# Local attention with half-precision parts, scores in both orientations, and an unrolled program six tiles deep

**Profile.** How to read it: one execution, slowest core, us unless ns; L and a number is a source line. 1 busy time by engine, 2 the same in 40 slices (tenths; PEclk the granted TensorE clock), 3 DMA queues, 4 the chain that set the end, 5 groups by cost and what they waited for, 6 DMA issues and landing times. The chain is left out here.

```text
span 4929.6 us, 90860 instructions
## 1 busy us (share of the span) xinstructions
PE 4274.3 (87%) x33700; PEld 2602.8 (53%) x33700; DVE 3429.7 (70%) x5931; ACT 2727.7 (55%) x4562; POOL 1024.5 (21%) x860
## 2 busy tenths in 40 slices
PE   7999997599987889996967899999999999745995
PEld 4888886477764567774644233232333333433664
DVE  4677777666655466664568688999998977466444
ACT  3566665466643356663423367677778777302552
POOL 1000001444431044442024000000000000212554
PEclk9999999899988999997989699999999999856998
DMA  1000001000001000001006200000000000102443
GB/s 55 1 1 1 1 1 36 7 15 15 17 17 35 1 11 15 15 17 47 0 13 144 35 12 10 4 10 3 10 4 3 10 11 6 46 30 88 98 98 93
DMA packets 174350, 127.84 MB, mean 26 GB/s; under 512 B 99569, under 2 KB 166085, under 8 KB 174021
## 3 DMA queue, kind: packets, MB, share of 16 engines
q1 hardware_dynamic: 135476, 73.11, 6.3%
q0 software_dynamic: 13440, 20.98, 2.3%
q10 hardware_dynamic: 25136, 29.64, 1.9%
HBM read 72.70 MB, written 33.55 MB: 22 GB/s over the span
## 5 line engine op out<-in xcount | busy, mean ns | idle before, releaser
L1940 DVE TENSOR_REDUCE s_tops<-ps 128x2 f32<-128x1024 f32 (+3 forms) x1152 | 1261.5, 1132 | 199.1 <-PE ps L1830 140.6
L1909 ACT ACTIVATE s_weights<-ps 128x1024 f32<-128x1024 f32 (+3 forms) x1152 | 1094.4, 953 | 394.1 <-PE ps L1842 204.3
L1861 PE MATMUL ps<-s_weights,v_flat 128*32 128x256 f32 (+1 forms) x8704 | 692.0, 390 | 6.8 <-ACT s_o_t L1915 5.9
L1826 PE MATMUL ps<-keys,s_q 48*128 48x512 f16 (+3 forms) x2304 | 436.7, 376 | 47.7 <-DMA s_q<-qk_parts 22.3
L1842 PE MATMUL ps<-s_q,keys 50*128 50x512 f16 (+3 forms) x2304 | 434.3, 374 | 31.5 <-DVE s_tops L1940 14.1
L948 ACT ACTIVATE la_scores<-la_scores,la_bias,la_qscale 128x256 f32<-128x256 f32 x512 | 302.9, 592 | 256.8 <-DVE la_bias L1022 254.3
L426 PE MATMUL ps<-a_qt,a_kt 128*128 128x256 f16 x3072 | 375.0, 273 | 3.8 <-POOL s_ones L410 3.8
L1842 PEld LDWEIGHTS ps<-s_q,keys 50*128 50x128 f16 x2304 | 111.8, 93 | 495.7 <-issue 291.7
L426 PEld LDWEIGHTS ps<-a_qt,a_kt 128*128 128x128 f16 x3072 | 300.7, 98 | 40.2 <-POOL s_ones L410 4.2
L1976 POOL CAST s_shift<-s_minus_top 128x16 f16<-128x16 f32 x32 | 6.3, 197 | 1493.3 <-DVE s_minus_top L1947 1493.3
L799 PE MATMUL ps<-la_wqkv,la_yt 128*128 128x512 f16 x1152 | 285.7, 386 | 19.3 <-DVE la_yt L1061 19.3
(11 more groups left out here) (338 smaller groups left out, 7623.8 us busy)
## 6 DMA issues: line engine op xcount, KB each, us to landing
ex_w_whole<-in_L_ffn_w_dram ACTq DMA_DIRECT2D x16, 1024.0 KB, 7.3
qk_parts<-a_parts SPq DMA_DIRECT2D x64, 128.0 KB, 2.4
keys<-qk_parts SPq DMA_DIRECT2D x48, 128.0 KB, 5.6
s_q<-qk_parts SPq DMA_DIRECT2D x48, 128.0 KB, 4.4
wqkv<-in_L_ffn_wqkv_dram SPq DMA_DIRECT2D x3, 1536.0 KB, 6.2
x<-in_x_dram SPq DMA_DIRECT2D x4, 1024.0 KB
a_table<-in_rope_dram POOLq DMA_DIRECT2D x8, 512.0 KB, 5.1
heads_out<-s_o_now SPq DMA_DIRECT2D x32, 128.0 KB, 1.9
```

The costliest lines, as they stand in the source:

```text
L1826: mm = pe.matmul(m.ps[:, bank, 0:width], b.q[rows(half, KEY_PARTS * L1_DH), place % 2, pair, t * P:(t + 1) * P], m.keys[rows(half, KEY_PAR ...
L1861: mm = pe.matmul(m.ps[h * QUAD:(h + 1) * QUAD, OUT, begin:end], m.v_flat[:, first:first + QUAD], weights[:, a % 2, h, begin:end], start=(k ...
L1909: act.activation(weights[:, a % 2, 2 * pair:2 * pair + 2, skip:CHUNK], m.ps[:, bank:end + 1, skip:CHUNK], ACT.Exp).then_inc(s["exp"], 1)
L1940: dve.tensor_reduce(tops[:, u % 2, :, i % 2, t, c], m.ps[:, bank:end + 1, 0:width], AX.X, ALU.max).then_inc(s["max"], 1)
```

**Old kernel.**

| what | value |
|---|---|
| time, median of 3 | 4928.44 us |
| the profiled execution's own time | 4931.27 us |
| its span in the trace | 4929.6 us |
| TensorE matmul busy, whole span | 4274.3 us (87%) |
| VectorE busy, whole span | 3429.7 us (70%) |
| ScalarE busy, whole span | 2727.7 us (55%) |
| GpSimd busy, whole span | 1024.5 us (21%) |
| first and last matmul of weights with v (L854) | 935.7 and 2292.7 us |
| same line: matmuls recorded | 2048, 32 in each of 64 tiles |

**Reference program.**

```python
def local_attention(q, k, v):
    bq = q.reshape(b, h, w, WINDOW, d) * QK_SCALE
    bk = k.reshape(b, h, w, WINDOW, d)
    bv = v.reshape(b, h, w, WINDOW, d)
    bk, bv = (look_around(bk), look_around(bv))   # the window before, then the own one
    sim = jnp.einsum('bhwid,bhwjd->bhwij', bq, bk)
    mask = (i < j) | (i > j + WINDOW) | (j == -1)
    sim = jnp.where(mask, -jnp.finfo(sim.dtype).max, sim)
    attn = jax.nn.softmax(sim, axis=-1)
    return jnp.einsum('bhwij,bhwjd->bhwid', attn, bv)
...
    h = shift_token(x)
    q, k, v = jnp.split(h @ wqkv, 3, axis=-1)
    q = l2norm(q) * qs
    k = l2norm(k) * ksc
    q, k = rotary_xpos(q, k)
    o = local_attention(q, k, v)
    x = x + o @ wo
```

**Modification.** q and k are divided by their norms on GpSimd, split into half-precision high and low parts, and turned by transfers, as y is. The scores are made twice, each time from three half-precision products: once with the queries on the partitions, from which VectorE takes the maxima, and once with the keys on the partitions. The negated maxima are turned by a transfer, written as a row into a band of masks by further transfers, and added to the second scores by a matmul with constants. ScalarE then takes the exponentials straight from PSUM, 1024 columns at a time, and the weights need no turning. The product with v gives heads by tokens, and a product with ones gives the sums in the same layout, from which VectorE takes reciprocals of 128 x 256 elements. The rotary table is rescaled in each tile by powers of two. The loop of two steps is replaced by 41 unrolled ones, with y turned six tiles ahead. The diff, cut to its core (removed lines mostly left out):

```diff
--- before.py
+++ after.py
@@ -43,6 +43,8 @@
+QK_GAIN = 16.0
+SOFTEN = QK_SCALE / QK_GAIN ** 2
...
+                sp.dma_start(m.rebase[:, :], f["rebase"]).then_inc(s["table_in"], 16)
+                sp.wait_ge(s["table_in"], 32)
...
+                for slot in range(2):
+                    pool.tensor_copy(m.band[:, slot, :, :, :], band[:, :, :].unsqueeze(1).broadcast_to([P, HEADS, 2, P]))
...
+    RING, SLOTS, EDGE = 6, 3, 16
+    Q_BANK, K_BANK, V_BANK, FOUND, SCORE, OUT = 0, 1, 2, 3, 5, 7
...
+    weights = m.w_all[:, :].rearrange("p (s r h g b q) -> p s r h g b q", s=2, r=ROUNDS, h=2, g=2, b=2)
...
+            for i in range(-7, TILES + 2):
+                step(i)
...
+                def turn_shift(w):
+                    sp.wait_ge(s["shift"], w + 1)
+                    sp.dma_start_transpose(shift_t[:, w % 2, :], shift[:, w % 2, :]).then_inc(s["shift_t"], 16)
+                def turn_k(w):
+                    sp.wait_ge(s["low"], w + 1)
+                    after(sp, s["score"], ROUNDS * (w - SLOTS + 1))
+                    after(sp, s["k_before"], w - SLOTS + 1)
+                    sp.dma_start_transpose(kt[:, w % SLOTS, :, :, 1, :].rearrange("p a g t -> p (a g) t"),
+                                           parts[:, w % 2, 1, :, :].rearrange("p a e -> p (a e)")).then_inc(k_in[w % 2], 16)
+                def turn_q(w):
+                    sp.dma_start_transpose(qt[:, w % SLOTS, :, :, 0, :].rearrange("p a g t -> p (a g) t"),
+                                           parts[:, w % 2, 0, :, :].rearrange("p a e -> p (a e)")).then_inc(q_in[w % 2], 16)
+                def place_shift(w):
+                    sp.wait_ge(s["shift_t"], 16 * (w + 1))
+                    after(sp, s["score"], ROUNDS * (w - 1))
+                    for b in range(2):
+                        if exists(w - b):
+                            sp.dma_start(m.band[0:1, (w - b) % 2, :, b, :], shift_t[0:HEADS, w % 2, :]).then_inc(rows_in[w % 2], 16)
+                def turn_y(w):
+                    sp.wait_ge(s["y_low"], w + 1)
+                    after(sp, s["v_mm"], w - RING + 2)
+                    if w % RING == RING - 1:
+                        after(sp, s["edge"], w // RING)
+                    at = EDGE + w % RING * P
+                    sp.dma_start_transpose(yt[:, :, :, at:at + P].rearrange("p a k t -> p (a k) t"),
+                                           y_parts[:, w % 2, :, :].rearrange("p a d -> p (a d)")).then_inc(y_in[w % 2], 16)
...
+                def normalise(w):
+                    pool.wait_ge(s["rnorm"], w + 1)
+                    pool.wait_ge(s["added"], w + 1)
+                    whole = straight[:, w % 2, :].rearrange("p (h d) -> p h d", d=DH)
+                    pool.tensor_tensor(whole, whole, rnorm[:, :].unsqueeze(2).broadcast_to([P, 2 * HEADS, DH]), ALU.mult).then_inc(s["qk"], 1)
+                def low_o(w):
+                    pool.wait_ge(s["ot_high"], w + 1)
+                    pool.tensor_tensor(ot[:, 1, :, :].rearrange("p g t -> p (g t)"), o[:, :, :].rearrange("p r t -> p (r t)"),
+                                       ot[:, 0, :, :].rearrange("p g t -> p (g t)"), ALU.subtract).then_inc(s["ot_low"], 1)
...
+                def norms(w):
+                    pool.wait_ge(s["ss"], w + 1)
                     pool.tensor_tensor(rnorm[:, :], ss[:, :], m.minus_half[:, 0:2 * HEADS], ALU.pow).then_inc(s["rnorm"], 1)
...
+                def find(w, r):
+                    if r == 0:
+                        landed(pe, q_in, w)
+                        landed(pe, k_in, w)
+                        after(pe, s["k_before"], w)
+                    after(pe, s["top"], ROUNDS * w + r)
+                    first = 0 if w else 1
+                    for g in range(2):
+                        for i, (own, key) in enumerate(TERMS):
+                            for h in range(2):
+                                mm = pe.matmul(m.ps[:, FOUND + h, g * 2 * P + first * P:(g + 1) * 2 * P],
+                                               qt[rows(h), w % SLOTS, own, 2 * r + g, 0, :],
+                                               kt[rows(h), w % SLOTS, key, 2 * r + g, first:2, :].rearrange("p b k -> p (b k)"),
+                                               start=(i == 0), stop=(i == len(TERMS) - 1), skip_group_check=True)
+                    mm.then_inc(s["found"], 1)
+                def score(w, r):
+                    rows_landed(pe, w)
+                    blocks = 1
+                    if exists(w + 1):
+                        blocks = 2
+                        rows_landed(pe, w + 1)
+                        pe.wait_ge(s["q_next"], w + 1)
+                    after(pe, s["exp"], ROUNDS * w + r)
+                    for b in range(blocks):
+                        for h in range(2):
+                            out = m.ps[:, SCORE + h, :].rearrange("p (g b q) -> p g b q", g=2, b=2)[:, :, b, :]
+                            first = head(r, h, 0)
+                            pe.matmul(out, m.spread[:, b, :], m.band[:, w % 2, first:first + 2, b, :], start=(b == 0), stop=False, skip_group_check=True)
+                    for g in range(2):
+                        for i, (own, key) in enumerate(TERMS):
+                            for h in range(2):
+                                mm = pe.matmul(m.ps[:, SCORE + h, g * 2 * P:(g * 2 + blocks) * P], kt[rows(h), w % SLOTS, key, 2 * r + g, 1, :],
+                                               qt[rows(h), w % SLOTS, own, 2 * r + g, 0:blocks, :].rearrange("p b q -> p (b q)"),
+                                               start=False, stop=(i == len(TERMS) - 1), skip_group_check=True)
+                    mm.then_inc(s["score"], 1)
...
+                def weigh(w, r):
+                    pe.wait_ge(s["exp"], ROUNDS * w + r + 1)
+                    pe.wait_ge(s["v"], w + 1)
+                    after(pe, s["o"], ROUNDS * w + r)
+                    blocks = [(w, 0)] + ([(w - 1, 1)] if w else [])
+                    for g in range(2):
+                        for kind in range(2):
+                            at = kind * 2 * P + g * P
+                            for i, (key, b) in enumerate(blocks):
+                                for h in range(2):
+                                    col = (2 * (2 * r + g) + h) * DH
+                                    by = ones[:, :] if kind else v[:, key % SLOTS, col:col + DH]
+                                    mm = pe.matmul(m.ps[rows(h), OUT, at:at + P], by, weights[:, key % 2, r, h, g, b, :],
+                                                   start=(i == 0), stop=(i == len(blocks) - 1), skip_group_check=True)
                     mm.then_inc(s["pv"], 1)
                 def project_o(w):
-                    need(pe, s["ot"], 16 * (w + 1))
+                    pe.wait_ge(s["ot_low"], w + 1)
+                    pe.wait_ge(s["v"], min(w + 3, TILES))
                     terms = [(k, p, q) for k in range(INNER // P) for p, q in TERMS]
                     for i, (k, p, q) in enumerate(terms):
-                        mm = pe.matmul(m.ps[:, OUT, 0:D], ot[:, p, k, :], wo[:, q, k, :], start=(i == 0), stop=(i == len(terms) - 1))
+                        mm = pe.matmul(m.ps[:, V_BANK, 0:D], ot[:, p, k, :], wo[:, q, k, :], start=(i == 0), stop=(i == len(terms) - 1))
                     mm.then_inc(s["proj"], 1)
-                def step(i, u):
-                    now, ahead, far, last = exists(i), exists(i + 1), exists(i + 2), exists(i - 1)
-                    if now:
-                        turn_weights(i, 0)
-                    if far:
-                        project_qk(i + 2, u, 0)
-                    if now:
-                        turn_weights(i, 1)
-                    if far:
-                        project_qk(i + 2, u, 1)
-                    if ahead:
-                        turn_qk(i + 1, 1 - u, 0)
-                    if now:
-                        turn_weights(i, 2)
-                    if ahead:
-                        turn_qk(i + 1, 1 - u, 1)
-                        project_v(i + 1, 1 - u)
-                    if now:
-                        turn_weights(i, 3)
-                    if last:
+                def step(i):
+                    if exists(i + 2):
+                        find(i + 2, 0)
+                    if exists(i):
+                        score(i, 0)
+                    if exists(i + 4):
+                        project_q(i + 4)
+                    if exists(i + 2):
+                        find(i + 2, 1)
+                    if exists(i + 4):
+                        project_k(i + 4)
+                    if exists(i + 1):
+                        project_v(i + 1)
+                    if exists(i):
+                        score(i, 1)
+                        weigh(i, 0)
+                    if exists(i - 1):
                         project_o(i - 1)
+                    if exists(i):
+                        weigh(i, 1)
...
+                def soften(w, r):
```

(156 more changed lines are left out.)

375 lines of the change are left out of this document (109 added, 266 removed).

**Effect.** New time over old: 0.9768, so faster.

| | before | after |
|---|---|---|
| time, median | 4928.38 us (4 runs, 4924.59 to 4930.61) | 4814.4 us (4 runs, 4805.06 to 4820.56) |
| profiled span | 4929.6 us | 4812.7 us |
| step of one tile, middle of a layer | 17.01 us | 14.94 us |
| TensorE busy in such a step | 15.6 us | 13.4 us |

The ratio is 0.9768, 95% interval 0.9751 to 0.9785: the change made the kernel 114 us faster. The step is the mean distance between the powers for the norms (L762 before, L849 after), one a tile, from 1850 to 2100 us.

The account below looks back on a forecast made before the run. TensorE was taken to bound the kernel before, VectorE after. 64 tiles times 1.3 us gained is 83 us; less 15 us a layer and some 10 us, about 43 us remain: 4885 us, 4810 to 4965 in 8 of 10 cases.

Parts of the forecast that it names:

- TensorE bounds the kernel before: Where the change acts, TensorE was taken as the limit: busy 183 of 200 us, 17.0 us a tile.
- TensorE's work after: TensorE in a tile of the changed kernel, put at 12.5 us, with pairs of 64-row matmuls running side by side.
- The five terms of the forecast: TensorE a tile: first scores 1.3 us, second 2.1, projections 3.9, weights with v and ones 3.8, output 1.3.
- VectorE takes over: After the change VectorE, at about 14.9 us a tile, was to be the limit instead of TensorE at 12.5.
- the second weighing and the next maxima wait in turn: Second product of weights with v waits for the first division, the next maxima behind it: 15.7 us a step.
- VectorE's sum of 14.9 us: VectorE a tile: reciprocals 3.7 us, maxima 4.0, low parts 1.3, rotation 2.5, sums 1.4, products 0.85, statistics 1.0, shift 0.15.
- the forecast's way to 5000 us: Chain from VectorE's maxima over GpSimd's norms and three transfers doesn't close within a step: 17.5 us steps; slower had 0.25.
- Sum of the steps: Gain over the attention's tiles: 64 tiles times 1.3 us is 83 us, at 15.7 us a step.
- The costs at the start: Time lost before the steady steps: 15 us more in each layer and some 10 us in the stage before.
- the part ahead of the first layer: The band's copies and an extra transfer in the stage before, put at some 10 us.
- the deeper start: Turned y, turned q and k and turned shifts before the first weights: 15 us more in each layer.

**Why the prediction was right and wrong.**

The direction was right. The size was not: 4885 us was forecast, 43 us of gain, and 114 us were measured.

- **The main cause.** The change takes TensorE's work in a tile from 15.6 to 13.4 us, and with it goes a closed round (a chain of waits from engine to engine that comes back to its start one tile later) of 16.0 us that lay just behind it: sums of squares, norms, turned q and k, scores, maxima, and the next sums. The step falls from 17.01 to 14.94 us. Less work for TensorE in the old order gives less than half of that fall, because the round stops it: with 2.6 us of projection products left out of the kernel before, the step fell only to 16.03 us and the time to 4869.23 us. With the turning of the weights left out instead, the steps at full clock took 16.0 us; with the products and the hand-overs of the turned weights left out together, 16.0 us at full clock again. Unrolling alone gave 4936.23 us, no gain. That the new order frees the kernel of the old round is read from the trace, in which no wait on turned q's copy is left; no run changed the depth of the order by itself.
- **TensorE bounds the kernel before: right, but with a neighbour unseen.** It was 92% busy, and the one wait of its own, 1.3 us for the copy of turned q, lay in its order. The round at 16.0 us behind it wasn't foreseen; that this did no harm to the forecast is luck, since the change removed it too.
- **TensorE's work after: 12.5 us forecast, 13.4 measured.** The five terms of the forecast add up to 12.4. Weights with v and ones came as forecast, 3.8 us, and the projections at 4.0. The second scores took 2.6 us rather than 2.1, the first 1.5 rather than 1.3, the output 1.5 rather than 1.3. It didn't reach the time, as TensorE has 1.5 us of room in each step.
- **VectorE takes over, and the second weighing and the next maxima wait in turn: right.** With the reciprocals cut to 32 columns the step fell to 13.46 us and the kernel to 4722.05 us, TensorE then busy 198.59 of 200 us. With 1.3 us more work for TensorE in each tile the time stayed at 4814.32 us. The reciprocals were forecast well: 1.85 us each, 1.75 measured.
- **VectorE's sum of 14.9 us: the step that failed.** It measures 13.36 us. The eight maxima were put at 4.0 us, which is what their two records of 418 and 82 ns come to when added up; but the next maximum starts with the second record, before the first has ended, the starts are 0.35 us apart, and eight take 2.87 us. That is 1.1 of the 1.5 us. The reciprocals with their products make 0.3 more (4.25 instead of 4.55), rotation, low parts, sums and statistics small amounts, and the copy of the shift 0.3 the other way.
- **The waits were put too low, which hid part of it:** 0.8 us forecast, 1.56 measured (0.74 for the first scores, 0.82 for the rotary tables). With VectorE's sum as forecast and the waits as measured the step would have been put at 16.5 us. The forecast had GpSimd lie beside the round, at 10.7 us a tile. Its work was sized well, 10.9 us, but its place was wrong: the rotation waits for its tables. With the table work put ahead of the output heads' low part that wait vanished, the step fell to 14.40 us and the time to 4785.58 us. So it is a closed round through TensorE, VectorE, ScalarE and GpSimd that holds the step at 14.94 us, and not one full engine. The transfers do lie beside it in the steady steps, where TensorE waits for nothing but the divided heads, and the forecast's way to 5000 us didn't come about.
- **Sum of the steps.** 15.7 us was forecast and 14.94 measured, against 17.0 before: 128 us in the steady steps rather than 83. That is 45 of the 71 us that the forecast missed. It also left out the short steps at the end of each layer, 50.9 us for the last five rather than 74.7. They brought 32 us more, net of what the end of before had of them; no reason for leaving them out was given.
- **The costs at the start: right in sum, partly by luck.** 40 us were forecast, 45.7 measured: 23.7 in the first layer, with 3.8 of it before the stage's weights are split, and 22.0 in the second. So the part ahead of the first layer was 3.8 us and not 10, and the deeper start about 20 and 22 us and not 15 a layer.

**What to carry to other kernels.**

When a row's operation and the read of its accumulator are two records, take the distance between starts in a timeline as the price, and not the sum of the two durations. Before work is taken off the fullest engine, look for the closed round that lies next behind it: here 2.6 us of TensorE's work bought 1.0 us. When two engines are both near 90% and neither is full, follow the waits once around the step; a change of order that shortens the round takes nothing away from the kernel's work and brought 29 us here, for swapping two calls, and extra work put just ahead of a wait may cost nothing (1.3 us a tile here). Look at durations too when two calls are swapped: here one of GpSimd's became 1.05 us shorter and another 1.04 us longer.

**What the runs showed of the hardware.**

- A reciprocal on VectorE is dear by the element: 351 ns for 128x32 in the run with short reciprocals and 1750 ns for 128x256, 6.2 ns an element between the two, while the product of the same 128x256 elements takes 424 ns in all. The Trainium skill, "VectorE: DVE Perf Modes", in its section on the fixed hardware budget, states that the reciprocal is an iterative division with a repeat count of 8. The traces show the price by the element and not the repeats.
- Less work for TensorE can cost its clock. Without the transposes of the weights the granted clock fell to 0.50 (1.2 GHz) in a part of 9 of 14 steps, and these took 17.25 us instead of 16.0; the kernel was only 9 us faster. Before one of the falls TensorE had waited 1.46 us and was busy 0.84 us in the 2 us from 2006 to 2008. The same wait stands in the steps whose clock stayed up (0.68 us busy from 1974 to 1976), and the changed kernel waits 1.51 us in each step with a clock of 1.00 in its window. What parts them wasn't tried.
- A GpSimd operation took about 1.05 us longer when it started together with the subtraction by which VectorE makes the low parts of q and k (128x1024, 1.21 us, both inputs in SBUF). In the changed kernel GpSimd's product of table and gain starts with it and takes 1512 ns on average. With GpSimd's table work moved ahead of the output heads' low part the same product starts 2.1 us before it and takes 457 ns; now the low part of y starts with it and takes 1.72 us, where it took 0.68. In the kernel before the same product takes 898 ns, and in the step looked at it overlaps a VectorE operation of 0.74 us. That the overlap is the cause is read from these traces; no run changed it alone.
